# Attention weights split in row layout and transposed by the DMA engines instead of TensorE

## The diff under test

The split is made from `e1` in row layout, into `p_hi` and `p_lo` (128 x 1024, fp16). Two DMA transposes per unit, issued by SyncE, write `pt_hi` and `pt_lo`, whose layout is now tile, block, row. The eight TensorE transposes are gone, and the aggregate waits for both DMA transposes. In a unit's program SyncE issues them behind the two transposes of the normalised rows, and the splits move from chunk 3 or 4 to chunk 0 (for the first unit of the loop to behind the exps on ScalarE, and to behind chunk 3 on VectorE). In the prologue the first pair stands behind the third load of W1 and ahead of the row loads, the second behind the loads of W2 and ahead of the first transposes of the normalised rows.

```diff
+            def transpose_p(w):
+                if w > 0:
+                    sp.wait_ge(s_agg, G * w)
+                sp.wait_ge(s_phi, w + 1)
+                sp.dma_start(pt_hi[:].rearrange("p t c n -> p (t c) n"), p_hi[:], transpose=True).then_inc(s_pthi, 16)
+                sp.wait_ge(s_plo, w + 1)
+                sp.dma_start(pt_lo[:].rearrange("p t c n -> p (t c) n"), p_lo[:], transpose=True).then_inc(s_ptlo, 16)
...
             load_w1(2)
+            transpose_p(0)
             load_adj(3)
...
                 load_w2(l)
+            transpose_p(1)
             transpose_n(0)
...
                 if u + 1 < U:
                     transpose_n(u + 1)
+                if u + 2 < U:
+                    transpose_p(u + 2)
...
-            def p_transposes(w):
-                pe.wait_ge(s_exp, T * (w + 1))
-                if w > 0:
-                    pe.wait_ge(s_y, T * w)
-                for t in range(T):
-                    for c in range(R):
-                        mm = pe.transpose(xb_pt[:, t // R, c, (t % R) * P:(t % R + 1) * P],
-                                          e1[:, t, c * P:(c + 1) * P], ident[:])
-                mm.then_inc(s_pt, 1)
...
                 if g == 0:
-                    pe.wait_ge(s_ptlo, w + 1)
+                    if w > 0:
+                        pe.wait_ge(s_y, T * w)
+                    pe.wait_ge(s_pthi, 16 * (w + 1))
+                    pe.wait_ge(s_ptlo, 16 * (w + 1))
                     pe.wait_ge(s_xlo, w + 1)
...
             def p_high(w):
-                act.wait_ge(s_pt, w + 1)
+                act.wait_ge(s_exp, T * (w + 1))
                 if w > 0:
-                    act.wait_ge(s_agg, G * w)
-                act.activation(pt_hi[:].rearrange("p g c i -> p (g c i)"), xb[:], ACT.Identity).then_inc(s_pthi, 1)
+                    act.wait_ge(s_pthi, 16 * w)
+                act.activation(p_hi[:], e1[:].rearrange("p t n -> p (t n)"), ACT.Identity).then_inc(s_phi, 1)
...
                 gelu(u, 0)
                 g_high(u, 0)
+                if agg_ and u > 0:
+                    p_high(u + 2)
...
             def p_low(w):
-                dve.wait_ge(s_pthi, w + 1)
-                dve.tensor_tensor(pt_lo[:].rearrange("p g c i -> p (g c i)"), xb[:],
-                                  pt_hi[:].rearrange("p g c i -> p (g c i)"), ALU.subtract).then_inc(s_ptlo, 1)
+                dve.wait_ge(s_phi, w + 1)
+                if w > 0:
+                    dve.wait_ge(s_ptlo, 16 * w)
+                dve.tensor_tensor(p_lo[:], e1[:].rearrange("p t n -> p (t n)"), p_hi[:], ALU.subtract)\
+                   .then_inc(s_plo, 1)
...
                 gl(u, 0)
+                if agg_ and u > 0:
+                    p_low(u + 2)
```

More of the change, by code:

```diff
@@ L113, in gnn_kernel @@
         e1 = sb("e1", [P, T, N], F32)
-        pt_hi = sb("pt_hi", [P, G, R, N], F16)
-        pt_lo = sb("pt_lo", [P, G, R, N], F16)
+        p_hi = sb("p_hi", [P, T * N], F16)
+        p_lo = sb("p_lo", [P, T * N], F16)
+        pt_hi = sb("pt_hi", [P, T, R, P], F16)
+        pt_lo = sb("pt_lo", [P, T, R, P], F16)
         x_hi = sb("x_hi", [P, T, D], BF16)
@@ L146, in gnn_kernel @@
         f2_bank = psum("f2_bank", [P, T, D], F32)
-        xb_pt = xb[:].rearrange("p (g c i) -> p g c i", g=G, c=R)
         xb_agg = xb[:].rearrange("p (t d) -> p t d", t=T)
@@ L179, in gnn_kernel @@
         s_rden = sem("s_rden")
-        s_pt = sem("s_pt")
+        s_phi = sem("s_phi")
+        s_plo = sem("s_plo")
         s_pthi = sem("s_pthi")
@@ L364, in aggregate @@
                     for i, (a, b, c) in enumerate(parts):
-                        mm = pe.matmul(xb_agg[:, g * R + r, :], a[:, g, c, r * P:(r + 1) * P], b[:, g * R + c, :],
+                        mm = pe.matmul(xb_agg[:, g * R + r, :], a[:, g * R + r, c, :], b[:, g * R + c, :],
                                        start=(i == 0), stop=(i == len(parts) - 1))
@@ L405, in _ @@
             scores(1)
-            p_transposes(0)
             pe.wait_ge(s_col, 48)
@@ L413, in _ @@
             scores(2)
-            p_transposes(1)
             shift_through_w1(2)
@@ L436, in iteration @@
                 hidden(u, 4)
-                if agg_:
-                    p_transposes(u + 2)
                 project(u, 1)
@@ L474, in exps @@
                 if w > 0:
-                    act.wait_ge(s_pt, w)
+                    act.wait_ge(s_plo, w)
                     act.wait_ge(s_rden, w)
@@ L547, in _ @@
             exps(0)
+            p_high(0)
             x_high(0)
-            p_high(0)
             act.wait_ge(s_col, 48)
@@ L554, in _ @@
             exps(1)
+            p_high(1)
             split_w2_high(0)
@@ L559, in _ @@
             store_mask(2)
-            p_high(1)
             leaky(2)
@@ L573, in iteration @@
                     exps(2)
+                    p_high(2)
                     x_high(2)
@@ L585, in iteration @@
                 gelu(u, 4)
-                if agg_:
-                    p_high(u + 2)
                 g_high(u, 4)
@@ L771, in _ @@
             make_mask(1)
+            p_low(0)
             row_max(1)
             negative_max(1)
-            p_low(0)
             for k in range(KD):
@@ L821, in iteration @@
                 gl(u, 3)
-                if agg_:
-                    p_low(u + 2)
+                if agg_ and u == 0:
+                    p_low(2)
                 if dots_:
```

## The program it belongs to

```python
for l in range(3):
    scores = leaky_relu((x @ w[l, :d])[:, :, None] + (x @ w[l, d:])[:, None, :] + b[l], 0.2)
    attn = softmax(where(mask, scores, -inf), axis=-1)
    h = layernorm(x + einsum('bij,bjd->bid', attn, x), g1[l], beta1[l])
    ff = gelu(h @ W1[l] + b1[l]) @ W2[l] + b2[l]
    x = layernorm(h + ff, g2[l], beta2[l])
out = layernorm(x_in + x)
```

## Baseline

| | |
|---|---|
| median of 3 runs | 1294.37 us (1292.11 to 1294.61) |
| profiled execution: its own time, its span | 1294.78 us, 1293.0 us |
| granted TensorE clock, mean | 0.98 |
| busy: TensorE, VectorE, ScalarE, GpSimd | 95%, 86%, 80%, 60% |
| chain of waits: TensorE in all; transposes L354; aggregate L365 | 86%; 3%; 9% |
| DMA engines busy, first two of 40 slices; 19th and 20th slice | 8 and 8 tenths; 1 and 1 tenths |

### Profiler output for the unedited kernel

How to read it: one execution, slowest core, us unless ns; L and a number is a source line. 1 busy time by engine, 2 the same in 40 slices (tenths; PEclk the granted TensorE clock), 3 DMA queues, 4 the chain that set the end, 5 groups by cost and what they waited for, 6 DMA issues and landing times.

```text
span 1293.0 us, 25254 instructions
## 1 busy us (share of the span) xinstructions
PE 1229.6 (95%) x8736; PEld 872.9 (68%) x8736; DVE 1109.4 (86%) x3322; ACT 1028.5 (80%) x1847; POOL 781.9 (60%) x621
## 2 busy tenths in 40 slices
PE   4879999999999999999999999999999999999993
PEld 3646666767667777776776776777677677667762
DVE  7769999999988888888888888888899999997755
ACT  4377887888788888878888888888889998998763
POOL 2426576556646646655664665566577767767753
PEclk9689999999999999999999999999999999999997
DMA  8822332243121212111111212211232233222311
GB/s 283 243 58 74 82 75 58 72 87 72 33 38 38 26 34 42 25 34 31 37 25 34 42 26 34 41 26 42 50 75 79 78 74 72 79 59 63 82 50 66
DMA packets 151952, 82.00 MB, mean 63 GB/s; under 512 B 108176, under 2 KB 144016, under 8 KB 151824
## 3 DMA queue, kind: packets, MB, share of 16 engines
q1 hardware_dynamic: 149520, 76.19, 25.2%
q10 hardware_dynamic: 2304, 4.20, 1.0%
HBM read 42.62 MB, written 12.58 MB: 43 GB/s over the span
## 4 chain that ended last, share of the span: by engine, by line
PE 86%; POOL 5%; DVE 4%; ACT 2%; issue 2%; DMA 1%; ACTq 0%; SPq 0%; POOLq 0%; DVEq 0%
PE f_bank L390 36%; PE f_bank L378 35%; PE xb L365 9%; PE xb L354 3%; PE s_bank L344 2%; PE f_bank L399 1%; POOL nrm L892 1%; POOL nrm L887 1%; POOL rs L876 1%; POOL x_lo L907 1%; POOL w_lo L911 1%; DVE x_store L738 1%; DVE mask L641 1%; DVE g_lo L727 1%; DMA attn_b_row<-in_L_gnn_attn_b 1%
## 5 line engine op out<-in xcount | busy, mean ns | idle before, releaser
L390 PE MATMUL f_bank<-w_hi,g_hi 128*128 128x256 bf16 x1536 | 418.6, 273 | 8.1 <-DVE x_store L733 3.1
L390 PE MATMUL f_bank<-w_lo,g_hi 128*128 128x256 bf16 x1536 | 418.6, 273 | 0.0
L390 PE MATMUL f_bank<-w_hi,g_lo 128*128 128x256 bf16 x1536 | 418.6, 273 | 0.0
L887 POOL TENSOR_TENSOR nrm<-nrm,g_row 128x1024 f32<-128x1024 f32 x48 | 113.8, 2371 | 341.0 <-DVE n_lo L721 341.0
L521 ACT ACTIVATE g_hi<-f_bank 128x512 bf16<-128x512 f32 x384 | 227.8, 593 | 108.2 <-PE f_bank L390 104.7
L513 ACT ACTIVATE f_bank<-f_bank,b_col 128x512 f32<-128x512 f32 x384 | 252.4, 657 | 76.6 <-PE f_bank L378 71.3
L378 PE MATMUL f_bank<-nt_hi,w_hi 128*128 128x512 f16 x768 | 293.0, 382 | 12.2 <-DVE g_lo L727 11.9
L378 PE MATMUL f_bank<-nt_lo,w_hi 128*128 128x512 f16 x768 | 292.9, 381 | 0.0
L378 PE MATMUL f_bank<-nt_hi,w_lo 128*128 128x512 f16 x768 | 292.9, 381 | 0.0
L727 DVE TENSOR_TENSOR g_lo<-f_bank,g_hi 128x512 bf16<-128x512 f32 x384 | 260.3, 678 | 25.7 <-ACT g_hi L521 24.6
L630 DVE SCALAR_TENSOR_TENSOR junk<-x_store,attn_row 128x256 f32<-128x256 f32 x384 | 239.1, 678 | 8.6 <-DMA attn_b_row<-in_L_gnn_attn_b 8.6
(11 more groups left out here) (66 smaller groups left out, 2111.8 us busy)
## 6 DMA issues: line engine op xcount, KB each, us to landing
x_store<-in_x SPq DMA_DIRECT2D x16, 512.0 KB, 5.0
stage<-in_adj SPq DMA_DIRECT2D x16, 512.0 KB, 3.9
mask<-mask_store SPq DMA_DIRECT2D x32, 256.0 KB, 2.7
stage<-in_x SPq DMA_DIRECT2D x16, 512.0 KB, 3.9
out<-stage SPq DMA_DIRECT2D x16, 512.0 KB, 2.9
x_store<-in_L_gnn_W SPq DMA_DIRECT2D x6, 1024.0 KB, 12.0
mask_store<-mask ACTq DMA_DIRECT2D x16, 256.0 KB, 3.3
g_row<-in_L_gnn_g SPq DMA_DIRECT2D x2, 384.0 KB, 11.6
```

Source lines behind the costliest of these rows:

```text
L390: mm = pe.matmul(f2_bank[:, t, :], a[q % 3][:, t * P:(t + 1) * P], b[:, l, c, :], start=(c == 0 and i == 0 and t % 2 == 0), stop=(c == FC ...
L887: pool.tensor_tensor(b, b, across(g1_row, layer(u)), ALU.mult).then_inc(s_hb1, 1)
```

## On the chip

The edit cost 1.7% of the run time.

The kernel after the change took 1315.41 us (median of 4 runs, 1315.25 to 1317.94), the kernel before, in the same session, 1294.23 us: a ratio of 1.0172 with a 95% interval of 1.0154 to 1.0189. The change made the kernel 21 us slower.

A forecast was written before the change was run, and what follows sets the result against it. The prediction took TensorE to bound the kernel in steady state (95% busy, 86% of the chain of waits). Its terms: 1294 - 40 (removed transposes) + 11 (late weights) + 10 (prologue) = 1275 us, range 1256 to 1299 us.

The forecast's parts named there:

- The removed TensorE work, 0.87 us a unit: Main loop: without the eight transposes each unit loses 0.87 us of TensorE work, 40 us for 46 units.
- Weights landing late, 11 us: Main loop: the weights' transposes, issued behind the rows', land late; mean stall 0.25 us a unit, 11 us back.
- The fear that four transposes in a row would delay each other: SyncE's queue in the loop: weights land 1 us late in each of the 46 units, 46 us back.
- The prologue, 10 us: Prologue: the first aggregate waits for DMA transposes behind some 8 MB of loads, about 10 us, most passed on.
- Neither engine is the bound: ScalarE and VectorE: the two splits keep their sizes and only move to the unit's start; no cost entered.
- The forecast's way to a slower kernel, 1310 us: Loop: four transposes delaying each other cost 46 us, with the prologue's 10 us 1310 us; slower by over 0.2%: chance 0.13.

## Looking back

### Why the prediction was wrong

The forecast was 1275 us, 19 us faster; measured were 1315.4 us, 21 us slower. The main cause of the slower kernel is the prologue: with the weights of the first three units transposed on TensorE as before, and all others by DMA, the kernel took 1292.3 us, 23.1 us less. The gain that was forecast on top of that is lost in the loop: 10.5 us to SyncE's order and 14 us or more to VectorE. Two terms of the forecast failed: the prologue, put at 10 us, cost 23.1 us, and VectorE's split, put at nothing, cost 14 us or more.

**The removed TensorE work, 0.87 us a unit: right.** Where nothing else holds TensorE, in units 14 to 34 of a run in which SyncE issues the weights' transposes ahead of the rows', the period is 24.17 to 24.20 us against 25.04 us before. TensorE's busy time fell by 35 us.

**Weights landing late, 11 us: right in mechanism, and in size partly by luck.** The forecast added four issues of about 1.3 us and 3.2 us to landing, and found 0.35 us of slack and a mean stall of 0.25 us. TensorE waited 19.6 us for the weights in the loop, 0.44 us a unit. With the weights' transposes issued ahead of those of the rows, which are needed later, all these waits went, and the kernel took 1304.9 us, 10.5 us less: where VectorE had become the limit, their end gave nothing. The fear that four transposes in a row would delay each other did not come true: the last one landed 3.2 us after its issue.

**The prologue, 10 us: the mechanism was right, the size wrong.** The forecast sized the delay of the first aggregate, and that was 9.25 us (34.92 instead of 25.67). It did not follow the queue to the second and third pair. The second, behind two loads of W2, made the delay 12.3 us. The third, in the first unit of the loop, stood behind a load of `adj` that waits for a mask of VectorE's and behind both transposes of the rows, and the delay was 20.0 us at unit 2. With these three units as in the kernel before, 23.1 us came back.

**"Neither engine is the bound", of ScalarE and VectorE: this step failed.** The forecast looked at busy shares (86% and 80%) and at sizes, and took the move of the splits to the start of the unit to be free. But VectorE and GpSimd form a loop in each unit: the low split of the rows, GpSimd's three large operations and reciprocal root (8.56 us), the second normalisation, and the rest of VectorE's unit up to the next row split. In the stretch behind the row split VectorE waits for GpSimd anyway, and there the old split of the weights had stood, at no cost. The change moved it, 1.22 us, to the other side of the loop, where VectorE had waited 2.18 us for TensorE in a unit of the middle layers but 0.55 us in one of the last layer. The last layer's period therefore did not fall by 0.87 us but rose by 0.33 us, and the units of the first layer in which VectorE also makes masks stayed at 25.0 us even with SyncE's order changed. With the first three units on TensorE and the weights' transposes issued first, the kernel took 1282.1 us; with VectorE's subtraction left out as well, 1268.1 us. So this part costs 14 us. That the split had cost nothing in its old place is read from the traces (8.56 us with it there and without it) and was not tested alone. That the longer dot products (55 us in sum) were not the cost was shown by moving them to the end of the unit, where GpSimd does not hold them: they then took 165 us in sum but lay on the loop's other side, and the kernel was slower by another 28 us. Nor can the split simply go behind the row split: there GpSimd held it for 3.00 us, TensorE waited for what stood behind it, and the kernel was slower by 23 us.

Worked out from these runs, with the removed transposes, the prologue, SyncE's order and VectorE's split in this order: 1294 - 40 + 23 + 10.5 + 14 = 1302 us. Of the 13 to 14 us that are left to 1315.4, most are in the last layer (24.80 instead of 24.14 us a unit in the run without the subtraction, 12 x 0.66 = 8 us, of which a wait of VectorE's of 0.41 us a unit is seen in the trace, for ScalarE, which had waited for GpSimd) and in the first one (26.37 instead of 25.72 us, 5 x 0.65 = 3 us, not looked into); some 2 to 3 us are not placed. What causes them stays open.

The forecast's way to a slower kernel, 1310 us, came near the time by another road: it needed weights 1 us late in each unit because four transposes delay each other, and TensorE waited 0.44 us a unit for another reason. That the times lie 5 us apart is luck.

### What to carry to other kernels

An operation that waits for nothing may still stand in another wait's shadow. Before moving one on an engine that "is not the bound", find the wait that its place covers (here 8.56 us behind the row split) and the idle time at the place where it goes to, in each stage of the kernel (2.18 us in the middle, 0.55 us in the last layer). An operation that newly reads both its operands from SBUF may also be held by GpSimd, which the old one was not (3.00 instead of 1.22 us). When work goes onto an in-order DMA queue, read all that stands ahead of it there, waits included, above all in the first units; and order the transfers by when they are needed.

### What the runs showed of the hardware

A VectorE operation with two fp32 or fp32 and fp16 operands in SBUF is held by a large GpSimd operation: 88 dot products in the kernel after were stretched to as much as 2.57 us instead of 0.42, and each ended 0.27 to 0.29 us behind the end of a GpSimd operation. The same split took 1.22 to 1.23 us beside GpSimd's operations when one operand lay in PSUM, and 3.00 us when both lay in SBUF. The Trainium skill says of this, in "GPSIMD Engine Reference", section "Key points", that GpSimd shares its SBUF interfaces with VectorE and contends with VectorE instructions that have two SBUF inputs; the trace agrees and gives the sizes.

A DMA transpose of 128 x 1024 fp16 mostly took SyncE 1.23 to 1.34 us to issue in the loop, now and then up to 2.9 us, and up to 8.01 us among the loads of the prologue; four in a row landed 3.2 to 3.7 us after their issue (medians).
